# Attention kernel on one core: cross score blocks exchanged for a carried state of key features and values

## The diff under test

The cross score blocks, their copies and their part of `contexts` go. In their place the keys' features of the first half are computed once more, with tokens on partitions (`key_tokens`, two times a tile, then a Relu by ScalarE in `keys_kept`), multiplied with the values to a state of 128 x 32 for each head pair and sequence (`state_summed`, two times a tile, copied by ScalarE in `state_kept`), and the second half's query features are multiplied with that state in `contexts`. The query features now have eight tiles instead of four, and the values lie in another order.

```diff
+            def key_tokens(i, o):
+                pe.wait_ge(feat_ready, 3 * (GROUPS * i + 2 * o + 1))
+                for r in range(2):
+                    g = 2 * o + r
+                    pe.wait_ge(stacked[g], 16 * COPIES * (i + 1))
+                    for b in range(NSEQ):
+                        last = mm(KT_BANK[r][:, b * 2 * P:(b + 1) * 2 * P], qk_stack[:, 1, g, b * S:b * S + P],
+                                  proj_parts[:, g * 2 * P:(g + 1) * 2 * P], start=True, stop=True)
+                    last.then_inc(kt_psum, 1)
+
+            def state_summed(i, o, par, dst):
+                pe.wait_ge(v_ready, i + 1)
+                pe.wait_ge(kt_ready, 2 * (SETS * i + o + 1))
+                for b in range(NSEQ):
+                    pairs = v_aug[par][:, 2 * b, :].rearrange("p (e w) -> p e w", e=2)
+                    for j in range(HG):
+                        at, to = (o * HG + j) * VW, (b * HG + j) * VW
+                        last = mm(dst[:, to:to + VW].rearrange("p (e w) -> p e w", e=2),
+                                  key_rows[o][:, j // 2, b, (j % 2) * P:(j % 2 + 1) * P], pairs[:, :, at:at + 2 * D],
+                                  start=True, stop=True)
+                last.then_inc(state_psum, 1)
...
             def scores(i, g, more):
...
-                if more:
-                    pe.wait_ge(feat_ready, 3 * (step + 2))
-                for b in range(NSEQ):
-                    for y in range(2):
-                        q, k = qf[2 * (g % 2) + y], kf[2 * (g % 2) + y]
-                        at = (2 * b + y) * P
-                        for e in range(2):
-                            rows = slice(e * M, (e + 1) * M)
-                            last = mm(CROSS_BANK[e][:, at:at + P], k[rows, b * S:b * S + P], q[rows, b * S + P:(b + 1) * S],
-                                      start=True, stop=True)
-                            if b == 1 and y == 1:
-                                last.then_inc(cross_psum, 1)
...
             def contexts(i, o, par):
...
-                for y in range(2):
+                for e in range(2):
                     for b in range(NSEQ):
                         for half in range(2):
+                            cols = slice(b * S + half * P, b * S + (half + 1) * P)
                             for j in range(HG):
-                                scored = aw[2 * o + y][:, b, j % 2, j // 2, :]
-                                at = y * 2 * HG * VW + (o * HG + j) * VW
-                                keys = v_aug[par][:, 2 * b + half, at:at + VW]
-                                rows = slice(j * VW, (j + 1) * VW)
-                                if half == 0:
-                                    mm(C_BANK[rows, b * S:(b + 1) * S], keys, scored[:, 0:S], start=(y == 0 and b == 0),
-                                       stop=False, tile_position=(0, j * VW), skip_group_check=True)
-                                else:
-                                    last = mm(C_BANK[rows, b * S + P:(b + 1) * S], keys, scored[:, S:AW], start=False,
-                                              stop=True, tile_position=(0, j * VW), skip_group_check=True)
+                                scored = aw[2 * o + j // 2][:, b, e, j % 2, half * P:(half + 1) * P]
+                                at = e * 2 * HG * VW + (o * HG + j) * VW
+                                mm(C_BANK[j * VW:(j + 1) * VW, cols], v_aug[par][:, 2 * b + half, at:at + VW], scored,
+                                   start=(e == 0 and b == 0 and half == 0), stop=(e == 1 and half == 0),
+                                   tile_position=(0, j * VW), skip_group_check=True)
+                pe.wait_ge(state_ready, 2 * (SETS * i + o + 1))
+                for b in range(NSEQ):
+                    cols = slice(b * S + P, (b + 1) * S)
+                    for j in range(HG):
+                        last = mm(C_BANK[j * VW:(j + 1) * VW, cols], state[:, b, j, :], qf[4 * o + j][:, cols],
+                                  start=False, stop=True, tile_position=(0, j * VW), skip_group_check=True)
                 last.then_inc(aw_used, 1)
...
             def jobs(i, g, par, first, second, last):
+                if g == 0:
+                    key_tokens(i, 0)
+                    if not first:
+                        pe.wait_ge(diag_ready, 4 * GROUPS * i - 3)
+                        state_summed(i - 1, 1, 1 - par, JOB_BANK)
...
                 if g == 2:
+                    key_tokens(i, 1)
+                    if first:
+                        pe.wait_ge(qk_low_ready, 2 * (i + 1) + 1)
+                    else:
+                        pe.wait_ge(ctxT_ready, SETS * i)
+                    state_summed(i, 0, par, C_BANK)
```

More of the change, by code:

```diff
@@ L66, in macaron_kernel @@
     VROW = 2 * (2 * HG * VW + VW // 2)
-    AW = S + P
     assert C == P and H * D == P and S == 2 * P and 2 * M == P and NSEQ == 2 and FC == 4
@@ L168, in macaron_kernel @@
         prob = sb("prob", [P, 2, SUB])
+        state = wqk_t[:, :, :].rearrange("p b (j w) -> p b j w", w=VW)
         qf = [sb(f"qf{i}", [P, T]) for i in range(4)]
         kf = [sb(f"kf{i}", [P, T]) for i in range(4)]
-        hid, yT = qf, kf[0:2]
+        hid, yT = qf[0:4], kf[0:2]
         with ExitStack() as first_ffn:
@@ L210, in macaron_kernel @@
         qk_stack = sb("qk_stack", [P, 2, GROUPS, T], F32R)
-        aw_odd = sb("aw_odd", [P, NSEQ, 2, 2, AW])
-        aw = [sb("aw_zero", [P, NSEQ, 2, 2, AW]), aw_odd, sb("aw_two", [P, NSEQ, 2, 2, AW]), aw_odd]
+        aw_odd = sb("aw_odd", [P, NSEQ, 2, 2, S])
+        aw = [sb("aw_zero", [P, NSEQ, 2, 2, S]), aw_odd, sb("aw_two", [P, NSEQ, 2, 2, S]), aw_odd]
         ctxT = [sb(f"ctxT{i}", [P, T]) for i in range(2)]
@@ L217, in macaron_kernel @@
         ctxnT = sb("ctxnT", [P, T])
+        qf += [sb(f"qf{i}", [P, T]) for i in range(4, 2 * GROUPS)]
+        key_rows = [sb(f"key_rows{o}", [P, 2, NSEQ, 2 * P]) for o in range(SETS)]
         hidh = [qk_stack[:, 0, g, :] for g in range(GROUPS)]
@@ L241, in macaron_kernel @@
         DIAG_BANK = [[bk[2], bk[3]], [bk[0], bk[1]]]
-        CROSS_BANK = [bk[4], bk[5]]
+        KT_BANK = [bk[4], bk[5]]
         Q_BANK, KEY_BANK = [bk[0], bk[4]], [bk[1], bk[5]]
@@ L335, in macaron_kernel @@
         diag_psum = sem("diag_psum")
-        cross_psum = sem("cross_psum")
+        kt_psum = sem("kt_psum")
+        state_psum = sem("state_psum")
         diag_ready = sem("diag_ready")
-        cross_ready = sem("cross_ready")
+        kt_ready = sem("kt_ready")
+        state_ready = sem("state_ready")
         wout_placed = sem("wout_placed")
@@ L397, in _ @@
                 for j in range(HG):
-                    row = j * VW + (g % 2) * 2 * D + g // 2
+                    row = (2 * (g % 2) + j // 2) * VW + (j % 2) * 2 * D + g // 2
                     sp.dma_start(wout_p[row:row + 2 * D - 1:2, :],
@@ L414, in stack @@
                     sp.wait_ge(feat_psum, 2 * PAIRS * (i - 1) + 4 * (g + 1))
+                    sp.wait_ge(kt_psum, 2 * (SETS * (i - 1) + g // 2 + 1))
                 for c in range(COPIES):
@@ L523, in clean_body @@
                     act.wait_ge(setup_psum, 1)
-                    nc.scalar.copy(wv_t[:, :].rearrange("p (y o c) -> p y o c", y=2, o=SETS),
-                                   TOK_BANK[:, 0:P].rearrange("p (o y c) -> p y o c", y=2, o=SETS)).then_inc(setup_copied, 1)
+                    nc.scalar.copy(wv_t[:, :].rearrange("p (e h d) -> p e h d", e=2, d=D),
+                                   TOK_BANK[:, 0:P].rearrange("p (h e d) -> p e h d", e=2, d=D)).then_inc(setup_copied, 1)
                     nc.scalar.copy(wout_t[:, :], TOK_BANK[:, P:2 * P]).then_inc(setup_copied, 1)
@@ L579, in features @@
                 for a, y in ((0, 0), (0, 1), (1, 1)):
-                    src, dst = ((Q_BANK, qf), (KEY_BANK, kf))[a]
+                    src = (Q_BANK, KEY_BANK)[a]
                     act.wait_ge(feat_psum, 4 * (GROUPS * i + g) + 2 * (a + 1))
-                    if y == 0 and not (first and g < 2):
-                        act.wait_ge(cross_psum, 2 * (GROUPS * i + g - 1))
+                    if y == 0 and not first:
+                        act.wait_ge(aw_used, SETS * (i - 1) + g // 2 + 1)
+                    if a == 1 and not (first and g < 2):
+                        act.wait_ge(diag_psum, 4 * (GROUPS * i + g - 1))
                     if first and g == 0 and a == 1:
                         act.wait_ge(ytok_psum, 2 * NT)
-                    nc.scalar.activation(dst[2 * (g % 2) + y][:, :], src[y][:, :], ACT.Relu).then_inc(feat_ready, 1)
+                    to = qf[2 * g + y] if a == 0 else kf[2 * (g % 2) + y]
+                    nc.scalar.activation(to[:, :], src[y][:, :], ACT.Relu).then_inc(feat_ready, 1)
             def normalise(n, tile):
@@ L595, in normalise, with keys_kept, state_kept @@
                 last.then_inc(xn_ready, 1)
-            def cross_copied(i, g, first):
-                for e in range(2):
[L600 to L604, removed]
```

(84 more changed lines are left out.)

## The computation

```python
def step(carry, inp):
    kv_state, k_state = carry
    q_ch, k_ch, v_ch = inp
    qp = jax.nn.relu(jnp.einsum('bhtd,hdm->bhtm', q_ch, proj))
    kp = jax.nn.relu(jnp.einsum('bhtd,hdm->bhtm', k_ch, proj))
    ctx_hist = jnp.einsum('bhtm,bhmd->bhtd', qp, kv_state)
    norm_hist = jnp.einsum('bhtm,bhm->bht', qp, k_state)
    aw = jnp.einsum('bhtm,bhsm->bhts', qp, kp) * mask
    ctx_intra = jnp.einsum('bhts,bhsd->bhtd', aw, v_ch)
    norm_intra = aw.sum(-1)
    out = (ctx_hist + ctx_intra) / (norm_hist + norm_intra + DELTA)[..., None]
    new_kv = kv_state + jnp.einsum('bhtm,bhtd->bhmd', kp, v_ch)
    new_k = k_state + kp.sum(2)
    return ((new_kv, new_k), out)
```

## Baseline

| | before |
|---|---|
| time, median of three runs | 888.21 us (888.02 to 888.60) |
| the profiled execution: its time, its span | 888.15 us, 886.4 us |
| TensorE (PE) busy | 857.0 us, 97% |
| TensorE weight loads (PEld) busy | 639.2 us, 72% |
| VectorE (DVE) busy | 691.4 us, 78% |
| ScalarE (ACT) busy | 587.3 us, 66% |
| GpSimd (POOL) busy | 365.7 us, 41% |
| DMA moved | 52.70 MB, mean 59 GB/s |
| chain of waits that ended last | PE 81%, DVE 10%, ACT 4% |

### Its profile

One profiled execution on the slowest core, in us unless ns is written; L12 is line 12 of the kernel. 1 busy time (PEld: TensorE's weight loads), 2 busy tenths in 40 slices (PEclk: granted clock), 3 DMA queues, 4 the chain that ended last, 5 costly groups with the idle time before them and its releaser, 6 DMA issues.

```text
span 886.4 us, 25232 instructions
## 1 busy us (share of the span) xinstructions
PE 857.0 (97%) x8496; PEld 639.2 (72%) x8496; DVE 691.4 (78%) x1953; ACT 587.3 (66%) x1105; POOL 365.7 (41%) x475
## 2 busy tenths in 40 slices
PE   5999999999998999999999999999999999999997
PEld 3566656566666888888888888888876777777775
DVE  6787888954567688888778778888769888888885
ACT  3666666655456666666656666666547898898885
POOL 5433453700001124221222112222117898898894
PEclk9999999999999999999999999999999999999999
DMA  9000000000004444444444334333400000000000
GB/s 243 15 1 2 1 2 1 13 0 0 0 0 114 112 113 102 114 118 118 118 118 110 101 101 102 98 100 102 119 26 24 25 24 12 24 24 12 24 24 24
DMA packets 46799, 52.70 MB, mean 59 GB/s; under 512 B 8032, under 2 KB 25952, under 8 KB 46752
## 3 DMA queue, kind: packets, MB, share of 16 engines
q1 hardware_dynamic: 45456, 52.06, 22.9%
q10 hardware_dynamic: 1296, 0.01, 0.1%
HBM read 5.58 MB, written 4.19 MB: 11 GB/s over the span
## 4 chain that ended last, share of the span: by engine, by line
PE 81%; DVE 10%; ACT 4%; issue 3%; POOL 1%; DMA 0%; DVEq 0%; POOLq 0%; SPq 0%; ACTq 0%
PE bank L1626 11%; PE bank L1658 7%; PE bank L1426 6%; PE bank L1474 6%; PE bank L1637 5%; PE bank L1379 4%; PE bank L1381 4%; PE bank L1380 4%; PE bank L1607 4%; PE bank L1661 3%; PE bank L1538 3%; DVE aw_odd L1187 3%; PE bank L1540 3%; PE bank L1539 3%; DVE rden L1204 2%
## 5 line engine op out<-in xcount | busy, mean ns | idle before, releaser
L1626 PE MATMUL bank<-qf,kf 64*128 64x128 f32 x2048 | 141.4, 279 | 4.9 <-DVE kf L1237 4.1
L1626 PEld LDWEIGHTS bank<-qf,kf 64*128 64x128 f32 x2048 | 128.7, 187 | 23.1 <-DVE kf L1237 10.2
L779 POOL TENSOR_TENSOR anTl<-xnT,anTh 128x512 fp32r<-128x512 f32 x14 | 18.0, 1284 | 186.1 <-ACT anTh L625 186.1
L760 POOL TENSOR_TENSOR ez<-two,z 128x32 f32<-128x32 f32 x16 | 93.5, 5846 | 1.3 <-DVE z L1153 0.6
L734 POOL TENSOR_TENSOR var_eps<-mean_var,eps_tile 128x4 f32<-128x4 f32 x48 | 14.9, 311 | 191.6 <-DVE mean_var L938 191.6
L586 ACT ACTIVATE qf<-bank 128x512 f32<-128x512 f32 x128 | 69.2, 595 | 33.8 <-PE bank L1607 33.8
L1187 DVE TENSOR_TENSOR aw_odd<-bank,causal 128x512 f32<-128x512 f32 x128 | 79.6, 684 | 4.7 <-PE bank L1626 2.9
L1237 DVE TENSOR_SCALAR kf<-bank 128x512 f32<-128x512 f32 x64 | 44.1, 688 | 50.0 <-PE bank L1607 49.9
L1136 DVE TENSOR_TENSOR qk_stack<-qf,qk_stack 128x512 fp32r<-128x512 f32 x94 | 65.3, 709 | 20.8 <-ACT qk_stack L493 19.5
L493 ACT CAST qk_stack<-qf 128x512 fp32r<-128x512 f32 x126 | 78.1, 620 | 2.5
L1426 PE MATMUL bank<-qf,w_clean 128*128 128x512 f32 x128 | 68.8, 622 | 0.0
(11 more groups left out here) (256 smaller groups left out, 2304.8 us busy)
## 6 DMA issues: line engine op xcount, KB each, us to landing
qk_stack<-qk_high SPq DMA_DIRECT2D x128, 128.0 KB, 2.7
qk_stack<-qk_low SPq DMA_DIRECT2D x128, 128.0 KB, 2.7
den<-ctxT SPq DMA_DIRECT2D x32, 128.0 KB, 2.4
ctxv<-ctxT SPq DMA_DIRECT2D x32, 128.0 KB, 2.2
out_x<-x_all SPq DMA_DIRECT2D x16, 256.0 KB, 2.3
x_all<-in_L_attn_x SPq DMA_DIRECT2D x7, 512.0 KB, 7.4
x_all<-in_L_attn_x SPq DMA_DIRECT2D x2, 256.0 KB, 4.7
w_clean<-in_L_ffn_W SPq DMA_DIRECT2D x2, 256.0 KB, 4.7
```

The lines of the kernel that those rows point to most:

```text
L760: nc.gpsimd.tensor_tensor(ez[:, :, :], two[:, :, :], z[:, :, :], ALU.pow).then_inc(ez_ready, 1)
L1626: last = mm(DIAG_BANK[b][e][:, at:at + P], k[rows, cols], q[rows, cols], start=True, stop=True)
```

## Timing with the edit

The kernel now needs 1.2% more time.

The changed kernel takes 898.05 us (median of four runs, 897.87 to 898.21) against 888.12 us for the kernel before in the same measurement. The ratio is 1.0116, with a 95% interval from 1.0104 to 1.0128: 9.9 us slower.

The account below looks back on a forecast made before the run. TensorE was taken to set attention's pace, busy 185.7 of 190 us. With its sum about level, waiting for VectorE was to net 0.3 to 1.1 us a tile, 4 to 17 us in 16 tiles: 898 us, range 877 to 912.

Parts of the forecast that it names:

- TensorE's sum: TensorE's work per attention tile: 4.4 us removed, 3.6 to 4.5 us added, so about level.
- a full weight load: In state_summed, a 128x128 f32 load per 32-column matmul was taken as the limit, about 0.11 us each: 2.6 to 3.5 us a tile.
- the steps of groups 1 and 3: New TensorE work ahead of groups 0 and 2 lengthens these by about 1.1 us each; groups 0 and 2 lose 1.3 us each.
- the gain of group 2: The 1.3 us TensorE saves in group 2, said to become waiting for VectorE's key feature before the next scores.
- The row of 1.5 us: Profile row used to price VectorE's two reciprocals behind group 2's masks, ahead of the key feature: 1.5 us.
- the 0.3 to 1.1 us that were given: Forecast net lengthening of each attention tile.
- 4 to 17 us in 16 tiles: Forecast total loss over attention, from 0.3 to 1.1 us more a tile.
- The way to the other side: In state_summed, full-weight short matmuls run at about 55 ns, 1.8 us a tile; kernel ends near 878 us; faster 0.33.
- about 1 us a tile less to do: ScalarE's work in attention was said to shrink by this much, off the path.

## Looking back

### Why the prediction was right

The cause of the measured outcome: in nearly every tile of attention TensorE now waits 1.1 us for VectorE's key feature in the scores of group 3, and it does so because the change took TensorE's work away just ahead of that wait and put about as much in elsewhere. In all, the scores wait 14.8 us for key features where they waited 4.1. Moving 1.2 us of VectorE's work (the statistics of a later tile) from ahead of that key feature to a place where VectorE idled brought the changed kernel from 898.05 to 884.31 us, while the same move left the kernel before at 887.64 us (ratio 1.000).

- That TensorE's sum would stay about level (4.4 us out, 3.6 to 4.5 us in a tile) was right, and one size was off. In the pieces of the chain of waits, from which the forecast was made, 4.4 us went and 4.8 us came: the two sets of key_tokens took 0.67 us each, 1.3 us where 1.0 was said, and the two of state_summed 3.4. Measured from start to start it is 4.8 us out (the cross blocks 0.99 us each) and 4.6 us in. Both ways divide the whole time of a tile, and book the passage from one kind of matmul to the next differently; by either, the sum moved by at most 0.4 us.
- That the state's sums would be priced by a full weight load, not by their 32 moved columns, was right as far as the runs go: 1.71 us for 16 instructions, 0.107 us each. With 128 moved columns in place of 32 the kernel took 897.67 us, the same; with 32 columns of weights and 128 moved, for as many multiplications, 868.26 us. Whether the narrower load or the four products side by side brings the second gain is not shown. The Trainium skill, page "TensorE: Matmul & The Clock Gate", section "LDWEIGHTS (loading the stationary operand)", puts a load at about the number of weight columns over 1.2, in ns; the estimates from that are 107 ns for 128 columns and 27 ns for 32. The trace agrees for the distance between instructions with 128 columns, 0.107 us; the load's own row lasts longer, 191 ns. With 32 columns, four side by side, the distance was 0.036 us, above the estimate.
- That the steps of groups 1 and 3 would grow by 1.1 us and those of groups 2 and 0 shrink by 1.3 us was right in kind and near in size. Between the starts of the scores, group 1's step went from 6.11 to 7.37 us, group 2's from 6.31 to 4.94 and group 0's from 6.61 to 5.16. Group 3's went from 5.24 to 7.67 us, of which 1.10 us is the wait.
- That VectorE's statistics and reciprocals behind group 2's masks would turn the gain of group 2 into a wait was right: 1.10 to 1.13 us in twelve tiles and 1.00 in one, where 1.3 was said. In the kernel before, VectorE itself waited 0.19 us for TensorE ahead of this key feature, and so much of the gain cost nothing. The row of 1.5 us from which the reciprocals were priced is that of the other two, behind group 3's masks; those behind group 2's took as long (1.74 against 1.75 us in the timeline of VectorE). The waits of 0.18 to 0.27 us that the kernel before had in group 0 are gone.
- A tile got 0.96 us longer, inside the 0.3 to 1.1 us that were given. But these bounds do not follow from their terms: 3.6 to 4.5 us in, 4.4 us out and a wait of 1.3 us make 0.5 to 1.4 us a tile, 8 to 22 us in 16 tiles. The measured tile lies in the middle of that.
- "4 to 17 us in 16 tiles" left the ends out. The 13 tiles in the middle cost 12.4 us, but behind them the changed kernel gains 3.3 us, 2.4 of it in the last tile of attention, where two waits of the kernel before for VectorE's masks (1.18 and 0.98 us) do not come up. That the total of 898.05 us stands so near the 898 us of the forecast is luck: with the middle of its own terms, 0.95 us in each of 16 tiles, it would have said some 903 us. The bounds that were too low made up for the first and the last tiles, where the changed kernel gains 2.6 us in all instead of losing about 3.
- The way to the other side, in which the state's sums run at 0.055 us for each full-weight matmul and the kernel gets faster, did not happen: they came every 0.107 us.
- That ScalarE would have about 1 us a tile less to do, off the path, was right: its busy time fell by 13 us.

### What to carry to other kernels

When a change moves work of the pacing engine from one place of a loop to another, the sum does not tell the time: write down for each step when the other engine's result arrives, and look for the place where the pacing engine arrives just in time today. Here work that was moved away from such a place became 1.1 us of waiting a tile, and moving 1.2 us of VectorE's work a tile to where VectorE idled gave 13.7 us of the whole kernel back. In a product with one narrow operand, try to move the wide one and load the narrow one: with full f32 weights and 32 moved columns a set of 16 instructions took 1.71 us, the other way round, four side by side, 0.57 us. The second way leaves the result turned round, and what it costs to use it so was not measured.

Before work is moved ahead in a loop, look at what it reads. Two reciprocals moved one group earlier ran into DMAs that stand behind eight others in the same queue, and cost 80 us: TensorE waited 4.2 us in each tile, and its next matmuls ran at a lower granted clock.

### What the runs showed of the hardware

Each DMA held SyncE's queue for 0.59 to 0.66 us. With the reciprocals moved, twelve in a row took from 520.81 to 528.05 us from the first issue to the last, over 7 us, and the data of the last landed 2.05 us after its issue.

After the stop of 4.1 us that the moved reciprocals brought to TensorE, TensorE's granted clock was at its lower level, 0.50 of full speed (1.2 GHz), and the 32 score matmuls took 3.79 us instead of 2.1. Stretches of that kernel (us; then busy us and instructions of PE, PEld, DVE, ACT, POOL; granted clock; DMA share; GB/s):

```profile
524.50:528.00 3.50, 3.50 (x33) 3.50 (x33) 0.49 (x1) 1.24 (x4) 0.00 (x0) 1.00 0.80 203
528.00:532.00 4.00, 1.00 (x8) 0.40 (x5) 1.88 (x3) 2.54 (x5) 0.48 (x1) 0.92 0.64 185
532.00:534.00 2.00, 0.87 (x8) 0.90 (x10) 1.62 (x3) 0.00 (x0) 0.79 (x1) 0.50 0.80 191
534.00:537.00 3.00, 3.00 (x32) 2.78 (x34) 1.38 (x3) 0.00 (x0) 0.00 (x0) 0.50 0.49 118
537.00:545.00 8.00, 7.97 (x137) 7.28 (x134) 6.49 (x18) 4.65 (x10) 1.62 (x4) 0.92 0.00 0
```

TensorE was busy through 528 us, stood from about 529 to 533, and was back at the full clock for most of the last stretch (mean 0.92). Its waits of 1.1 us in the changed kernel did not show this: the granted clock from 470 to 660 us was 1.00.
